# Query part and chunk loop of a cross attention in one block, clears and loads placed earlier, and two weight splits of a feed-forward placed behind other waits

**Profile.** How to read it: one execution, slowest core, us unless ns; L and a number is a source line. 1 busy time by engine, 2 the same in 40 slices (tenths; PEclk the granted TensorE clock), 3 DMA queues, 4 the chain that set the end, 5 groups by cost and what they waited for, 6 DMA issues and landing times. The chain is left out here.

```text
span 2264.6 us, 44140 instructions
## 1 busy us (share of the span) xinstructions
PE 1973.3 (87%) x17797; PEld 1085.4 (48%) x17800; DVE 1633.7 (72%) x2842; ACT 994.9 (44%) x1404; POOL 679.4 (30%) x704
## 2 busy tenths in 40 slices
PE   4799999999588356899999999999999999767896
PEld 1355555555445222355555555555555555434542
DVE  4399999999654794477777777777777776446676
ACT  2399998989410321233333333333333333202332
POOL 1344454444310450023332333333333332121010
PEclk8899999999699567999999999999999999988898
DMA  4133322332120401000000000000000000110400
GB/s 141 51 91 94 94 72 70 94 95 57 29 112 31 171 0 37 21 22 21 21 21 21 21 21 22 21 21 21 22 21 22 21 2 2 48 70 0 154 0 19
DMA packets 40091, 106.16 MB, mean 47 GB/s; under 512 B 19281, under 2 KB 21585, under 8 KB 33745
## 3 DMA queue, kind: packets, MB, share of 16 engines
q1 hardware_dynamic: 39888, 103.35, 14.8%
HBM read 75.42 MB, written 1.05 MB: 34 GB/s over the span
## 5 line engine op out<-in xcount | busy, mean ns | idle before, releaser
L1352 POOL TENSOR_SCALAR a1c_p_hi<-a1c_pf 128x512 f16<-128x512 f32 x272 | 201.6, 742 | 666.0 <-ACT a1c_pf L1408 623.5
L403 POOL TENSOR_SCALAR a0c_p_hi<-a0c_r 128x1024 f16<-128x1024 f32 x128 | 154.6, 1208 | 282.4 <-DVE a0c_r L492 279.5
L1377 ACT ACTIVATE a1c_k_hi<-PS 128x512 f16<-128x512 f32 x136 | 81.2, 597 | 326.8 <-PE PS L1214 326.8
L497 DVE TENSOR_TENSOR a0c_p_lo<-a0c_r,a0c_p_hi 128x1024 f16<-128x1024 f32 x128 | 202.4, 1581 | 0.9 <-POOL a0c_p_hi L403 0.9
L1557 DVE TENSOR_TENSOR a1c_p_lo<-a1c_pf,a1c_p_hi 128x512 f16<-128x512 f32 x272 | 198.2, 730 | 6.0 <-POOL a1c_p_hi L1352 6.0
L1408 ACT ACTIVATE a1c_pf<-PS,a_maskc 128x512 f32<-128x512 f32 x256 | 175.1, 686 | 48.9 <-PE PS L1719 39.0
L1384 ACT ACTIVATE a1c_v_hi<-PS 128x512 f16<-128x512 f32 x136 | 81.6, 600 | 258.8 <-PE PS L1224 206.0
L1500 DVE CUSTOM_DVE_ANT_0 a1c_junk<-PS,a1c_maskr 128x512 bf16<-128x512 f32 x256 | 175.8, 687 | 18.4
L492 DVE TENSOR_TENSOR a0c_r<-PS,a0c_r 128x1024 f32<-128x1024 f32 x128 | 155.3, 1213 | 24.9 <-ACT a0c_r L452 24.7
L1475 DVE SCALAR_TENSOR_TENSOR a1c_k_lo<-PS,a1c_k_hi 128x512 f16<-128x512 f32 x136 | 93.8, 689 | 106.3 <-ACT a1c_k_hi L1377 106.3
L1482 DVE SCALAR_TENSOR_TENSOR a1c_v_lo<-PS,a1c_v_hi 128x512 f16<-128x512 f32 x136 | 94.0, 691 | 86.7 <-ACT a1c_v_hi L1384 85.3
(11 more groups left out here) (357 smaller groups left out, 4791.7 us busy)
## 6 DMA issues: line engine op xcount, KB each, us to landing
a_cf<-in_ctxT SPq DMA_DIRECT2D x16, 1024.0 KB, 5.2
a0c_ks<-a0c_k_hi SPq DMA_DIRECT2D x128, 128.0 KB, 2.4
a1c_cf<-in_ctx SPq DMA_DIRECT2D x16, 1024.0 KB, 4.8
a0c_ks<-a0c_k_lo SPq DMA_DIRECT2D x64, 128.0 KB, 2.4
f_w<-in_w SPq DMA_DIRECT2D x4, 1024.0 KB, 8.7
f_w<-in_w SPq DMA_DIRECT2D x1, 4096.0 KB, 19.8
s1q_w<-in_L1a_wT SPq DMA_DIRECT2D x3, 1024.0 KB, 7.6
w_gate_raw<-in_w_gate SPq DMA_DIRECT2D x1, 2816.0 KB, 9.5
```

What stands on the lines that cost most here:

```text
L403: nc.gpsimd.tensor_scalar(p_hi[:, u % 4, :], r[:, u % 4, :], 1.0, 0.0, ALU.mult, ALU.add)\
L497: nc.vector.tensor_tensor(p_lo[:, u % 4, :], r[:, u % 4, :], p_hi[:, u % 4, :], ALU.subtract)\
L1352: nc.gpsimd.tensor_scalar(p_hi[:, v % 4, :], pf[:, v % 2, :], 1.0, 0.0, ALU.mult, ALU.add)\
```

**Old kernel.**

| What | us |
|---|---|
| the profiled execution's own time, its span | 2266.41, 2264.6 |
| TensorE busy, VectorE busy, in the span | 1973.3 (87%), 1633.7 (72%) |
| layer norm block begins | 7.4 |
| one projection of twelve matmuls, first chunk | 2.59 |
| key-bias matmuls (L299) | 3.60 |
| evacuation and split of one key tile (L429, L478) | 0.60 and 0.69 |
| cq, cq_hi, cq_lo (L331, L316, L333) | 2.28, 1.90, 2.28 |
| eight copies of cq into `qs`, first to last issue | 42.81 to 47.18 |
| four small clears of `v_hi` and `v_lo` | 53.98 to 55.2 |
| first copy into `ks` issued | 81.70 |
| idle of TensorE behind the first score, for the low part of chunk 1 | 3.19 |
| feed-forward: first 16 operations of L1018 and L1021, each | 0.48 and 0.43 |
| feed-forward: second `next_weights`, three operations | 835.11 to 850.50 |
| feed-forward: last VectorE operation ends | 863.87 |

**Reference program.**

```python
x = x + _L0_xattn_ref(_layernorm(x), ctx_1024, Wq, bq, Wk, bk, Wv, bv, Wo, bo)
x = x + _L0_attn_ref(_layernorm(x), ...)
x = x + _L0_ffn_ref(_layernorm(x), clip_x, clip_down, w_gate, w_up, w_down)
x = x + _L1_xattn_ref(ctx_1024, _layernorm(x), ...)
...
def stablemax(x):                       # in place of the softmax of _L0_xattn_ref, 16 heads of 32
    s = jnp.where(x >= 0, x + 1.0, 1.0 / (1.0 - x))
    return s / jnp.sum(s, axis=-1, keepdims=True)
...
def _L0_ffn_ref(x, clip_x, clip_down, w_gate, w_up, w_down):
    xq = _act_fake_quant(x, clip_x[0])  # scale from the maximum of |x|, rounded, clipped to -128..127
    gate = jnp.einsum('bsh,ih->bsi', xq, _weight_fake_quant(w_gate))
    up = jnp.einsum('bsh,ih->bsi', xq, _weight_fake_quant(w_up))
    h = _act_fake_quant(jax.nn.silu(gate) * up, clip_down[0])
    return jnp.einsum('bsi,hi->bsh', h, _weight_fake_quant(w_down))
```

**Modification.** The query block is merged into the chunk block, and its buffers share memory with those of the chunk loop. The clears of `acc`, `v_hi`, `v_lo` and the first `ks` run on GpSimd in the layer norm block; the second `ks` is cleared behind the high part of chunk 0. The load of chunk 1 waits for the key-bias matmuls. The key-bias matmuls stand behind the third projection of chunk 0, and cq is made between the fourth and the fifth. In the feed-forward `next_weights` waits for `diag_done` and for `hc_done`.

```diff
-def layer_norm(nc, g, name, src, z, zT=None, affine=None, loads=()):
+def layer_norm(nc, g, name, src, z, zT=None, affine=None, loads=(), clear=None):
...
+            if clear is not None:
+                @block.gpsimd
+                def _(pool):
+                    clear(pool)
...
+            def clear(pool):
+                nc.gpsimd.memset(acc[:], 0.0).then_inc(cleared, 1)
+                for e in range(2):
+                    nc.gpsimd.memset(v_hi[e][:, :, :, W - 1:W], 1.0).then_inc(ones_set, 1)
+                    nc.gpsimd.memset(v_lo[e][:, :, :, W - 1:W], 0.0).then_inc(ones_set, 1)
+                pool.wait_ge(ones_set, 4)
+                nc.gpsimd.memset(ks[0][3 * DH:ROWS, :, :, :], 1.0).then_inc(ones_set, 1)
+
+            layer_norm(nc, g, "a0ln", g.x, z, zT, clear=clear,
+                       loads=[(wq[:].rearrange("p k n -> p (k n)"), d["L0x_wqT"], loaded),
+                              (bq[:], d["L0x_bq"], loaded), (bkm[:], d["L0x_bkm"], loaded),
+                              (w_raw[:, 0, :], d["L0x_wkT"], w_in[0]), (cf[0][:], d["ctxT"][0], loaded_c[0]),
+                              (w_raw[:, 1, :], d["L0x_wvT"], w_in[1])])
...
# SyncE, ahead of stack_keys(0)
+                    sp.wait_ge(q_hi_done, KT)
...
+                    sp.wait_ge(key_bias, KT)
+                    sp.dma_start(cf[1][:], d["ctxT"][1]).then_inc(loaded_c[1], 16)
+                    sp.wait_ge(cq_hi_done, 1)
+                    sp.wait_ge(cq_lo_done, 1)
+                    for j in range(HG):
+                        sp.dma_start(qs[3 * DH:3 * DH + 1, j, :, :], cq_hi[j:j + 1, :, :]).then_inc(qs_in, 16)
+                        sp.dma_start(qs[3 * DH + 1:ROWS, j, :, :], cq_lo[j:j + 1, :, :]).then_inc(qs_in, 16)
                     stack_keys(0)
...
# GpSimd, behind the high part of chunk 0
-                    for e in range(2):
-                        nc.gpsimd.memset(v_hi[e][:, :, :, W - 1:W], 1.0).then_inc(ones_set, 1)
-                        nc.gpsimd.memset(v_lo[e][:, :, :, W - 1:W], 0.0).then_inc(ones_set, 1)
-                    pool.wait_ge(ones_set, 4)
-                    for e in range(2):
-                        nc.gpsimd.memset(ks[e][3 * DH:ROWS, :, :, :], 1.0).then_inc(ones_set, 1)
+                    pool.wait_ge(c_hi_done, KT)
+                    nc.gpsimd.memset(ks[1][3 * DH:ROWS, :, :, :], 1.0).then_inc(ones_set, 1)
                     pool.wait_ge(ones_set, 6)
+                    pool.wait_ge(qs_in, 16 * 5 * HG)
...
# ScalarE (the weight splits and the query part stand ahead of this)
                     for n in range(8):
                         evacuate(0, n)
+                        if n == 3:
+                            act.wait_ge(cq_done, 1)
+                            nc.scalar.copy(cq_hi, cq[:]).then_inc(cq_hi_done, 1)
+                    act.wait_ge(w_lo_done, 2)
...
# VectorE (the same)
                     for n in range(8):
                         split_lo(0, n)
+                        if n == 3:
+                            dve.wait_ge(key_bias, KT)
+                            nc.vector.tensor_scalar(cq[:], g.PS[0:HG, 0:KT, :], 1.0, None, ALU.add).then_inc(cq_done, 1)
+                            dve.wait_ge(cq_hi_done, 1)
+                            nc.vector.tensor_tensor(cq_lo, cq[:], cq_hi, ALU.subtract).then_inc(cq_lo_done, 1)
...
# TensorE (the query product stands ahead of this)
+                    for n in range(8):
+                        pe.wait_ge(w_lo_done, 1 if n < 4 else 2)
+                        project(0, n)
+                        if n == 2:
+                            for f in range(KT):
+                                pe.wait_ge(q_done, f + 1)
+                                nc.tensor.matmul(g.PS[0:HG, f, :], bkm[:, f, :], qf[:, f, :], start=True, stop=True)\
+                                    .then_inc(key_bias, 1)
                     pe.wait_ge(ones_set, 6)
-                    for n in range(8):
-                        project(0, n)
...
# quantised_ffn_0, GpSimd
                     nc.gpsimd.partition_all_reduce(tops[:, i:i + 1], top[:, i:i + 1], P, reduced_max)\
                         .then_inc(all_done, 1)
+                    if i == 0:
+                        pool.wait_ge(diag_done, KT)
+                    else:
+                        pool.wait_ge(hc_done, FT0)
                     next_weights(i)
```

More of the change, by code:

```diff
@@ L246, in context_attention_0 @@
         with ExitStack() as sub:
[L247 to L333, removed]
@@ L335, in context_attention_0 @@
-        with ExitStack() as sub:
             s = Memory(nc, sub, "a0c")
@@ L344, in context_attention_0 @@
             p_hi, p_lo = s.sb("p_hi", [P, 4, 2 * BANK], F16), s.sb("p_lo", [P, 4, 2 * BANK], F16)
+            z = p_hi[:].rearrange("p a n -> p (a n)").bitcast(F32).rearrange("p (b n) -> p b n", b=B)
+            zT = s.sb("zT", [P, KT, D])
+            wq, bq = s.sb("wq", [P, KT, D]), s.sb("bq", [P, KT])
+            q_hi, q_lo = s.sb("q_hi", [P, KT, D], F16), s.sb("q_lo", [P, KT, D], F16)
+            bqs, bkm = s.sb("bqs", [P, KT]), s.sb("bkm", [P, KT, HG])
+            cq = s.sb("cq", [HG, KT, D])
+            w_raw = r[:].rearrange("p (i a) n -> p i (a n)", i=2)
+            qf = cf[1][:].rearrange("p (k n) -> p k n", k=KT)
+            cq_hi, cq_lo = c_hi[1][0:HG, :, :], c_lo[1][0:HG, :, :]
+            loaded, product, q_done = s.sem("loaded"), s.sem("product"), s.sem("q_done")
+            w_in, w_hi_done, w_lo_done = [s.sem("w_in0"), s.sem("w_in1")], s.sem("w_hi_done"), s.sem("w_lo_done")
+            q_hi_done, q_lo_done, scaled = s.sem("q_hi_done"), s.sem("q_lo_done"), s.sem("scaled")
+            key_bias, cq_done, cq_hi_done, cq_lo_done = (s.sem("key_bias"), s.sem("cq_done"), s.sem("cq_hi_done"),
+                                                         s.sem("cq_lo_done"))
+            cleared = s.sem("cleared")
             ones_set, c_hi_done, c_lo_done = s.sem("ones_set"), s.sem("c_hi_done"), s.sem("c_lo_done")
@@ L380, in stack_keys @@
                                 .then_inc(ks_in[e], 16)
+                    sp.wait_ge(q_hi_done, KT)
+                    for j in range(HG):
+                        rows = slice(j * DH, (j + 1) * DH)
+                        sp.dma_start(qs[0:DH, j, :, :], q_hi[rows, :, :]).then_inc(qs_in, 16)
+                        sp.dma_start(qs[2 * DH:3 * DH, j, :, :], q_hi[rows, :, :]).then_inc(qs_in, 16)
+                    sp.wait_ge(q_lo_done, KT)
+                    for j in range(HG):
+                        sp.dma_start(qs[DH:2 * DH, j, :, :], q_lo[j * DH:(j + 1) * DH, :, :]).then_inc(qs_in, 16)
+                    sp.wait_ge(key_bias, KT)
+                    sp.dma_start(cf[1][:], d["ctxT"][1]).then_inc(loaded_c[1], 16)
+                    sp.wait_ge(cq_hi_done, 1)
+                    sp.wait_ge(cq_lo_done, 1)
+                    for j in range(HG):
+                        sp.dma_start(qs[3 * DH:3 * DH + 1, j, :, :], cq_hi[j:j + 1, :, :]).then_inc(qs_in, 16)
+                        sp.dma_start(qs[3 * DH + 1:ROWS, j, :, :], cq_lo[j:j + 1, :, :]).then_inc(qs_in, 16)
                     stack_keys(0)
@@ L455, in _ @@
                     nc.scalar.preload_act_table_set(LN_EXP_SET)
+                    for i, hi in enumerate((wk_hi, wv_hi)):
+                        act.wait_ge(w_in[i], 16)
+                        nc.scalar.activation(hi[:], w_raw[:, i, :], ACT.Copy, scale=W_SCALE).then_inc(w_hi_done, 1)
+                    act.wait_ge(scaled, 1)
+                    for f in range(KT):
+                        act.wait_ge(product, f + 1)
+                        nc.scalar.activation(qf[:, f, :], g.PS[:, f, :], ACT.Identity, bias=bqs[:, f:f + 1],
+                                             scale=DH ** -0.5).then_inc(q_done, 1)
+                        act.wait_ge(q_done, f + 1)
+                        nc.scalar.copy(q_hi[:, f, :], qf[:, f, :]).then_inc(q_hi_done, 1)
                     for n in range(8):
                         evacuate(0, n)
+                        if n == 3:
+                            act.wait_ge(cq_done, 1)
+                            nc.scalar.copy(cq_hi, cq[:]).then_inc(cq_hi_done, 1)
+                    act.wait_ge(w_lo_done, 2)
                     for c in range(NCH):
@@ L505, in accumulate @@
                                 .then_inc(acc_done, 1)
-                    for k in range(KT):
-                        context_lo(0, k)
+                    dve.wait_ge(loaded, 48)
+                    nc.vector.tensor_scalar(bqs[:], bq[:], DH ** -0.5, None, ALU.mult).then_inc(scaled, 1)
+                    for i, (hi, lo) in enumerate(((wk_hi, wk_lo), (wv_hi, wv_lo))):
+                        dve.wait_ge(w_hi_done, i + 1)
+                        nc.vector.scalar_tensor_tensor(out=lo[:], in0=w_raw[:, i, :], scalar=W_SCALE, in1=hi[:],
+                                                       op0=ALU.mult, op1=ALU.subtract).then_inc(w_lo_done, 1)
+                        if i == 0:
```

(27 more changed lines are left out.)

**After the run.** Run time went down by 1.3%.

The changed kernel takes 2235.86 us (median of 4 runs, 2232.8 to 2236.96), against 2263.2 us for the kernel before (4 runs). The ratio is 0.9871, with a 95% interval of 0.9852 to 0.9889. The profiled execution took 2236.96 us with a span of 2235.2 us, 29.4 us less than the span before. Busy times hardly moved: TensorE 1971.9 us (1973.3 before), VectorE 1626.0 us (1633.7 before). What went is waiting.

A forecast was written before the change was run, and what follows sets the result against it. The prediction took the wait before the first cross attention's first score, with TensorE kept fed behind it, and the feed-forward's end as bounds: 2263.2 less 18.8 less 10.7 gives 2233.7 us, range 2226 to 2241.

The forecast's parts named there:

- The other outcome that it named: First score 10 us later, using up the feed-forward's gain: kernel ends near 2264 us; same 0.02, slower 0.03.
- The ramp of the cross attention: First cross attention up to its scores: 15.6 us sooner at the first, 3.2 us more behind it, 18.8 us in all.
- The step that mattered: Layer norm: four normalising operations wait for the first key clear, so the block ends near 23 instead of 16.5 us.
- near 2228 us without the stall: Whole kernel: forecast time if the key clear did not stall VectorE in the layer norm.
- the serial sum: Layer norm's end to first score: operations up to cq reach 61 us, copies add 5 and 9.7 us: 75.8 us.
- a shift to carry through unchanged: Behind the first score TensorE is kept fed, so an earlier start there carries through to the kernel's end.
- The feed-forward, forecast at 10.7 us: Quantised feed-forward: block ends at 853.2 instead of 863.9 us, 10.7 us sooner.
- The rounding loop: Feed-forward: three stretched VectorE operations return to 0.43 to 0.48 us each, 1.4 us together; loop ends at 837.7 us.
- The step that failed: Feed-forward: three VectorE operations between 835.09 and 850.8 us counted as stretched; GpSimd's 15.4 us split then ends the block.

**Why the prediction was right, and where a term was off.**

The prediction was 2233.7 us, in a range of 2226 to 2241 us; the measured time is 2235.86 us. The other outcome that it named, a first score 10 us later than before because the clears stall the serial copies, did not come.

**The main cause.** The kernel became 27 us faster mainly because two waits on GpSimd left the path: the first projection of the first cross attention no longer waits for two clears of 13.79 us, and the rounding loop of the feed-forward no longer runs beside a GpSimd split that holds it. With only TensorE's wait for the clears moved behind the projections in the kernel before, it took 2251.4 against 2265.05 us. With only the split's wait for the rounded values taken out of the changed kernel, it took 2246.51 against 2235.86 us. In the traces the lead over the kernel before is 18.87 us at the second score, 20.86 us at the second maximum over the partitions in the feed-forward, and 29.07 us at its last addition; the two profiled executions end 29.4 us apart, the medians 27.3 us.

**The ramp of the cross attention, forecast at 18.8 us, came to 18.87 us.** The step that mattered was to charge the moved clear against the layer norm. In the kernel before, a four-column operation of VectorE took 1.84 us beside a GpSimd clear of 1.86 us; so the forecast let the four normalising operations wait for the key clear and the block end near 23 us. They took 8.12 in place of 1.92 us, and the next block began at 22.8 us. With that clear taken out of the layer norm, they took 1.92 us and the first score came at 67.39 instead of 74.76 us. So the place that the change chose for the clear costs 5.8 to 7.4 us at the first score. The kernel with it elsewhere took 2231.4 us, where the forecast had put it near 2228 us without the stall; its interval overlaps that of the change. From the layer norm on, the serial sum (query product, projections, key bias, the operations on cq, eight copies, key copies) gave 75.8 us for the first score, and it came at 74.76 us. The Trainium skill states the mechanism in "SBUF — State Buffer", section "Who interferes with whom": VectorE in its two-port modes and GpSimd share one pair of ports, held for a whole instruction. The trace agrees: the first of the four operations took 6.753 us and ended at 17.7 us, just behind the 6.92 us clear (17.4 us). That the whole ramp agrees to a tenth is luck: the first score came 16.65 and not 15.6 us sooner, and behind it 2.2 and not 3.2 us were won. TensorE, idle for 7.25 us ahead of the first score, ran from there to the second at a granted clock of 0.50, the lower level of 1.2 GHz, so the three groups of the projection between them took 1.91, 1.91 and 1.82 us, against 1.03 us each in the next one.

**How much of it is the merged block.** Moving one wait in the kernel before brought the second score 15.99 us sooner, 14.3 us of it by the wait. The other 4.6 us of the 18.87 us belong to the rest: query part and projections in one block, the context of the second chunk ready in time (3.3 us of idle time that the moved wait alone leaves), less the stall in the layer norm. With the first key clear out of the layer norm the second score came at 71.89 us, 27.62 us sooner than before: without the stall the rest comes to about 13 us there, nearly as much as the wait. Its parts were not separated further.

**The lead does not travel unchanged.** It fell to 15.62 us at the end of the cross attention and was back at 19.63 us in the feed-forward. The chunk loop repeats in 31.2 us, but some rounds take 32.9 us, where the granted clock of TensorE sinks. The view of stretches of the changed kernel (stretch, length, busy us of TensorE, its weight loads, VectorE, ScalarE and GpSimd, each with its count, granted clock, share of DMA, GB/s) shows one such place, behind an idle time of TensorE of 1.90 us that ended at 141.04 us:

```profile
130.00:140.00 10.00, 9.14 (x124) 5.77 (x122) 10.00 (x10) 9.84 (x12) 4.59 (x4) 1.00 0.64 179
140.00:150.00 10.00, 8.96 (x89) 4.89 (x90) 6.99 (x9) 6.32 (x8) 3.00 (x2) 0.83 0.01 2
150.00:160.00 10.00, 10.00 (x110) 5.74 (x108) 10.00 (x11) 9.81 (x12) 6.48 (x6) 1.00 0.12 27
```

A mean of 0.83 over 10 us is 3.4 us at the lower level, 1.2 GHz, which costs 1.7 us. Five such dips fall into the loop of the changed kernel and three into that of the kernel before; at up to 1.7 us each, the two more make up the 3.25 us. Why they fall where they do is not settled by these runs. The lost time came back in the self-attention; over its first 58 us (from 615.4 us) the granted clock was 0.97, and 0.91 in the same stretch of the kernel before (from 631.1 us). The forecast took a shift to carry through unchanged, and by chance it did at the end.

**The feed-forward, forecast at 10.7 us, came to 9.4 us, and that is the mis-sized term.** The rounding loop did come free. The forecast then let GpSimd's split end the block, 25.8 us behind the second maximum; the block took 28.25 us from there. The step that failed was to take only the rounding operations for exposed. The additions to x also read two tiles from SBUF, and beside GpSimd's reads they took 2.08, 2.21 and 7.71 us in place of 0.69 us, so VectorE ended 1.88 us behind GpSimd (834.80 against 832.92 us), and the split itself took 15.9 and not 15.4 us. The second part of the block thus gave 8.2 us and not 10.7; another 1.2 us came from its first part, between the two maxima, for which nothing had been forecast. That 1.2 us is not the first weight split's new wait, for four operations on a diagonal: without it the first part took 30.74 us, with it 30.50 us, and in the kernel before 31.73 us. The traces put it down to TensorE's clock. Where only TensorE's wait for the clears was moved, the first part took 31.82 us, and its first four groups of gate and up matmuls 6.32 us, at a granted clock of 0.53; in the changed kernel the four took 5.00 us, 3.2 us of it at 0.51 and the rest at 1.00. The 1.32 us between them is all by which the two first parts differ. Why the clock rose sooner is not shown. The same section of the Trainium skill says that an instruction with two SBUF inputs contends with a GpSimd instruction that reads SBUF and not with one that only writes it. Both halves show here: the additions were held beside the split, and the low part of the key weights, with two SBUF inputs, took 2.29 us beside the second key clear, as it did without it.

**What to carry to other kernels.**

Ask for each early wait whether it stands where its data is first used: one line moved in the old kernel was worth 12 of the 27 us that a merged block and a new memory plan brought. Before moving GpSimd work to a quiet place, list what VectorE does there: here a tensor_scalar from SBUF to SBUF was held by a clear and by the split alike, an addition of two SBUF tiles by the split, and the work behind them paid. When work moves off one loop it lands on another, so cost the new neighbours by the same rule as the old ones.

**What the runs showed of the hardware that was not expected.**

An addition of two SBUF tiles on VectorE, which the forecast had not counted as exposed to GpSimd, took up to 7.71 us for 512 columns. A clear of two partitions by 8192 float16 columns took 6.92 us, one of 128 partitions by 8192 float32 columns, in the self-attention, 6.93 us, and one of 128 partitions by 2112 float32 columns 1.86 us: in these three the number of columns sets the time, not that of partitions and not the width.
